# Softmax row maxima subtracted once per block of two key tiles, on four 32-row tiles

## The edit

In 93 blocks (those whose predecessor but one has no projection behind it, the first block excepted) four matmuls of 32 rows each subtract the maxima for both heads and both steps at once, in front of the logits; they start the accumulation that the logits then end. They wait until both exponentials of the block before are done. In the other 67 blocks each step still subtracts its maxima behind its logits, now with two matmuls of 32 rows in place of 64. The maxima and the block pattern are laid out four times over the partitions for this, which takes one more small VectorE copy for each pair.

```diff
     for i in range(4):
-        blk[i, i] = 1.0
-        blk[64 + i, i] = 1.0
+        for r in range(4):
+            blk[32 * r + i, i] = 1.0
...
+        def less_max(B, e, start, stop):
+            pair, b = BLOCKS[B]
+            off = k_tile(pair // NP, 2 * b + e)[1]
+            for h in range(2):
+                r = slice(64 * h + 32 * e, 64 * h + 32 * e + 32)
+                ins = pe.matmul(S_p[e][:, h, off:512], negs[r, :], mneg[pair % 2][r, off:512],
+                                start=start, stop=stop, tile_position=(64 * h + 32 * e, 0))
+            return ins
+
         def logits(g):
...
-            if g >= 2:
+            joint = B > 0 and B - 2 not in FILL
+            if joint and e == 0:
+                pe.wait_ge(e_a, 2 * B)
+                for e2 in range(2):
+                    less_max(B, e2, True, False)
+            elif g >= 2 and not joint:
                 pe.wait_ge(e_a, g - 1)
             if e == 1 and B >= 2 and B - 2 in FILL:
                 evicted(FILL[B - 2])
             for h in range(2):
                 r = slice(64 * h, 64 * h + 64)
-                pe.matmul(S_p[e][:, h, off:512], k_t[r, p % 2, kt * 128:kt * 128 + 128], QA[c % 2][r, p, off:512],
-                          start=True, stop=False, tile_position=(64 * h, 0))
-            for h in range(2):
-                r = slice(64 * h, 64 * h + 64)
-                ins = pe.matmul(S_p[e][:, h, off:512], negs[r, :], mneg[pair % 2][r, off:512],
-                                start=False, stop=True, tile_position=(64 * h, 0))
+                ins = pe.matmul(S_p[e][:, h, off:512], k_t[r, p % 2, kt * 128:kt * 128 + 128], QA[c % 2][r, p, off:512],
+                                start=not joint, stop=joint, tile_position=(64 * h, 0))
+            if not joint:
+                ins = less_max(B, e, False, True)
             ins.then_inc(s_pe, 1)
...
             if kc == c:
                 ve.drain()
-                ve.reduce_max(mx[pair % 2].rearrange("p (h q) -> p h q", h=2)[:, :, qt], t[:, :, 0:w],
-                              axis=AX.X).then_inc(rm_v, 1 if c == 0 else 2)
+                m = mx[pair % 2].rearrange("p (h e q) -> p h e q", h=2, e=2)
+                ins = ve.reduce_max(m[:, :, 0, qt], t[:, :, 0:w], axis=AX.X)
+                if qt == 3:
+                    ve.drain()
+                    ins = ve.tensor_copy(m[:, :, 1, 0:4], m[:, :, 0, 0:4])
+                ins.then_inc(rm_v, 1 if c == 0 else 2)
```

## What the kernel has to compute

```python
def layernorm(x): return (x - mean(x)) / sqrt(var(x) + 1e-5)

xn = layernorm(x)                                  # x: (8, 2048, 1024), fp32
q, k, v = xn @ Wq + bq, xn @ Wk + bk, xn @ Wv + bv # 16 query heads in 4 groups, 4 key heads, 64 wide
logits = einsum('bghnd,bmhd->bghnm', q / 8, k)     # causal mask
out = einsum('bghnm,bmhd->bghnd', softmax(logits), v)
s = (layernorm(out) * ln_g + ln_b) @ Wo + bo
# fp4(): blocks of 16, scale = max|x| / 6, rounded to the E2M1 grid, and back
h = silu(fp4(xn) @ fp4(w_gate).T) * (fp4(xn) @ fp4(w_up).T)   # 2816 wide
g = silu(fp4(h) @ fp4(w_down).T)
return x + s * g
```

## Baseline

| | |
|---|---|
| time, median of 3 (lowest 3307.35) | 3308.84 us |
| the profiled execution's own time | 3304.57 us |
| its span, slowest core (others from 3296.8) | 3302.7 us |
| TensorE busy, matmuls | 3205.2 us, 97% |
| VectorE busy | 1791.7 us, 54% |
| ScalarE busy | 1010.5 us, 31% |
| TensorE's share of the chain that ended last | 91% |
| TensorE busy in 1100 to 1425 us (chunk c = 3) | 317.53 of 325 us |
| ScalarE busy in the same stretch | 192.74 of 325 us |
| mean granted TensorE clock in that stretch | 1.00 |
| idle before TensorE's L722 (transpose of maxima), whole kernel | 1.5 us |

### Its profile

How to read it: one execution, slowest core, us unless ns; L and a number is a source line. 1 busy time by engine, 2 the same in 40 slices (tenths; PEclk the granted TensorE clock), 3 DMA queues, 4 the chain that set the end, 5 groups by cost and what they waited for, 6 DMA issues and landing times.

```text
span 3302.7 us, 38201 instructions; the slowest of 8 cores (3296.8 to 3302.7 us)
## 1 busy us (share of the span) xinstructions
PE 3205.2 (97%) x12172; PEld 1357.2 (41%) x12172; DVE 1791.7 (54%) x3140; ACT 1010.5 (31%) x1329; POOL 154.6 (5%) x269
## 2 busy tenths in 40 slices
PE   7899999999989999999999999999999999999999
PEld 3343333333333333344444444444444444444444
DVE  5676777767776774155366666556666300435000
ACT  2344644665556775422111111111111000111000
POOL 0010100010000000000010001000000000000000
PEclk9999999999999999999999999999999999999999
DMA  5322032101321001114343234541222322223332
GB/s 166 101 73 71 27 105 94 58 26 52 109 77 58 25 32 53 61 60 145 108 147 130 78 120 143 186 137 60 77 79 91 119 97 78 78 69 112 127 115 88
DMA packets 84642, 299.75 MB, mean 91 GB/s; under 512 B 10080, under 2 KB 10464, under 8 KB 79712
## 3 DMA queue, kind: packets, MB, share of 16 engines
q1 hardware_dynamic: 58336, 215.53, 19.5%
q10 hardware_dynamic: 17152, 50.34, 5.0%
q0 software_dynamic: 8960, 31.46, 2.7%
HBM read 241.71 MB, written 55.57 MB: 90 GB/s over the span
## 4 chain that ended last, share of the span: by engine, by line
PE 91%; ACT 3%; issue 2%; DVE 2%; DMA 1%; ACTq 0%; DVEq 0%; SPq 0%
PE ps L882 37%; PE ps L896 18%; PE ps L742 15%; PE ps L785 7%; PE ps L762 6%; PE ps L806 3%; PE ps L713 2%; ACT mem L974 2%; PE ps L766 1%; PE ps L729 1%; ACT mem L1023 0%; DMA mem<-wu 0%; ACT mem L936 0%; DMA wgq<-mem 0%; DMA mem<-wq 0%
## 5 line engine op out<-in xcount | busy, mean ns | idle before, releaser
L882 PE MATMUL ps<-mem 128*128 128x512 f32 x2816 | 1209.5, 592 | 0.0
L882 PEld LDWEIGHTS ps<-mem 128*128 128x128 f32 x2816 | 535.0, 190 | 673.9 <-issue 673.9
L896 PE MATMUL ps<-mem 128*128 128x512 f32 x1408 | 604.8, 592 | 0.0
L742 PE MATMUL ps<-mem 128*128 128x512 f32 x1152 | 518.9, 603 | 12.5 <-DVE mem L1312 10.9
L1013 ACT ACTIVATE mem<-mem 128x1024 bf16<-128x1024 f32 (+2 forms) x156 | 139.7, 896 | 1004.7 <-DVE mem L1185 1004.7
L896 PEld LDWEIGHTS ps<-mem 128*128 128x128 f32 x1408 | 267.5, 190 | 336.7 <-issue 336.7
L742 PEld LDWEIGHTS ps<-mem 128*128 128x128 f32 x1152 | 214.1, 191 | 299.8 <-issue 298.5
L974 ACT ACTIVATE mem<-ps 128x1024 bf16<-128x1024 f32 (+2 forms) x320 | 287.6, 899 | 100.7 <-PE ps L713 89.5
L1453 DVE TENSOR_TENSOR mem<-mem,ps 128x512 f32<-128x512 f32 x88 | 60.6, 688 | 472.0 <-PE ps L882 440.7
L762 PE MATMUL ps<-mem 64*128 64x512 f32 (+3 forms) x1280 | 297.6, 542 | 7.1 <-ACT mem L952 1.8
L1023 ACT ACTIVATE mem<-ps 128x1024 f32<-128x1024 f32 (+1 forms) x320 | 278.3, 902 | 45.8 <-PE ps L766 40.0
(11 more groups left out here) (97 smaller groups left out, 1877.1 us busy)
## 6 DMA issues: line engine op xcount, KB each, us to landing
mem<-wgq SPq DMA_DIRECT2D x88, 512.0 KB, 3.7
mem<-wuq SPq DMA_DIRECT2D x88, 512.0 KB, 4.6
mem<-wdq SPq DMA_DIRECT2D x32, 1408.0 KB, 7.6
mem<-wq ACTq DMA_DIRECT2D x32, 512.0 KB, 3.6
mem<-wo ACTq DMA_DIRECT2D x32, 512.0 KB, 3.8
mem<-wg SPq DMA_DIRECT2D x18, 512.0 KB, 3.7
mem<-wu SPq DMA_DIRECT2D x18, 512.0 KB, 3.7
wgq<-mem SPq DMA_DIRECT2D x18, 512.0 KB, 2.8
```

Of the source, the lines that this page charges most:

```text
L742: ins = pe.matmul(bank, w[:, i, :], src[:, i, :], start=(i == 0), stop=(i == 7))
L882: ins = pe.matmul(S_p[gi % 2][:, w, :], GW[gi % 2][:, w, i, :], XB[c % 2][:, i, :], start=(i == 0), stop=(i == 7))
L896: ins = pe.matmul(o_bank(di), DW[di % 2][:, i, :], hq[G_IX[c] % 2][:, i, :], start=(i == 0), stop=(i == NHC - 1))
```

## A guess before measuring

Prediction: TensorE bounds attention; 35 us behind projections + 10 us joint with scores - 1 us joint without = 44 us, less 6 us absorbed, so 3309 + 38 = 3347 us, range 3310 to 3372.

## On the chip

Change in run time: +0.81%.

The changed kernel takes 3349.62 us (median of four, lowest 3347.3), against 3308.84 before; the ratio is 1.0081, 95% interval 1.0044 to 1.0118. It is slower: by 0.8% (27 us) by this ratio, and by 41 us, 1.2%, from median to median. What sets the two figures apart is not shown here.

What follows compares the result with a forecast made beforehand.

Steps and rivals of the forecast that it cites:

- largest term: In 67 attention blocks behind projections, four tile-shape changes each add 0.52 us (0.10 + 0.21 + 0.10 + 0.11), 35 us.
- What a change costs: On TensorE, switching between 64-row and 32-row tiles costs about 0.10 us into values, 0.21 us into fp32 logits.
- What the joint subtraction saves: Joint blocks: with scores 0.31 us added less 0.18 saved, times 79, 10 us lost; 14 without scores gain about 1 us.
- the earlier wait for both exponentials and the VectorE copy: In attention: the wait costs about nothing, as the score ahead already waits for a later ScalarE copy; the copy is hidden.
- What waits absorb: Part of the 37 us that scores wait for ScalarE's copies in attention absorbs added time; 6 us taken off.

## Review

### Why the prediction was right in its direction and mechanism and wrong in its largest term

**The main cause.** The kernel became slower because TensorE now goes to and fro between 64-row tiles (scores, logits) and 32-row tiles (the subtraction of the maxima), and a change of tile shape holds it up. With the order, the waits and the copy of the change kept, but every subtraction on 64-row tiles, the kernel was as fast as before (ratio 0.9998, 0.9985 to 1.0011). With 32-row tiles and nothing joint it was 1.0141 (1.0121 to 1.0161). The changed kernel's subtractions keep TensorE busy for 33 us less than before, and its attention part takes about 20 us longer (19.3 us on core 5; 19.7 us over all cores when it ran again). The Trainium skill, TensorEngine Tiling (Array Packing), section "Key Properties", says that changing the tiling mode, and not only the tile, drains the engine; the traces here agree that a change holds the engine up, and put a size to it. A weight load that ran 0.43 us ahead of its matmul while both sides had 64 rows now starts together with it; the start comes about 0.10 us later for that, and a group of fp32 logits behind the change takes some 0.10 us more on top.

**What a change costs** was forecast from two other changes of shape, to 128-row column tiles and back, as about 0.10 us into or out of bf16 tiles and 0.21 us into fp32 logits, though no row showed 64 rows next to 32. This held: four changes were to cost 0.52 us in a block, and cost 0.53 us between score and values (2.68 to 3.21 us) where no other wait stood in the way, in the kernel with 32-row subtractions and nothing joint.

**What the joint subtraction saves** held too for the full blocks. With scores, two changes of 0.31 us together against 0.21 us of streaming saved make 0.10 us more, and without scores a small gain was forecast, 1 us over 14 blocks; in the traces blocks of 5.40 us became 5.50 us, and blocks of 5.06 us became 4.96 us. Over all joint blocks the forecast was 10 us lost less 1 us won; measured on core 5, which was free of the low clock told of below, are 6.3 less 0.6 us. Most of the difference is in the 27 periods that subtract for diagonal tiles: little streaming is saved there, so they were to lose most, and they lose 2.0 us together on core 5. That the scores' waits for ScalarE's copies take up the rest there is likely, but no run tested it. That the earlier wait for both exponentials and the VectorE copy cost about nothing held as well: with both kept, and no 32-row tile, the kernel took what it took before.

**The step that failed** is the term for the 67 blocks behind projections: 67 times 0.52 us, 35 us. Measured are 13.6 us on core 5, and 15.7 us over all cores when the kernel ran again. It took all these blocks as bound by TensorE alone, and most are not: in just these blocks the second logits must wait until ScalarE has evicted the projection from their PSUM bank. A block behind a projection in the kernel before, with narrow diagonal tiles (TensorE, core 5), and the one that answers to it after (L776 is L762 of before, L754 is L766, L797 is L785):

```profile
1183.83 0.39 PE L713 MATMUL ps<-mem 64*128 64x512 bf16 x2
1184.05 0.59 PE L762 MATMUL ps<-mem 64*128 64x256 f32 x4
1184.48 0.27 PE L766 MATMUL ps<-mem 64*128 64x256 bf16 x2
1185.24 0.49 PE L762 MATMUL ps<-mem 64*128 64x128 f32 x4 [0.49 <-ACT mem L959]
1185.54 0.25 PE L766 MATMUL ps<-mem 64*128 64x128 bf16 x2
1186.16 0.39 PE L713 MATMUL ps<-mem 64*128 64x512 bf16 x2 [0.37 <-ACT mem L974]
1186.50 1.06 PE L785 MATMUL ps<-mem 128*32 128x512 f32 x8
```

```profile
1205.02 0.39 PE L713 MATMUL ps<-mem 64*128 64x512 bf16 x2
1205.24 0.59 PE L776 MATMUL ps<-mem 64*128 64x256 f32 x4
1205.77 0.28 PE L754 MATMUL ps<-mem 32*128 32x256 bf16 x2
1206.43 0.49 PE L776 MATMUL ps<-mem 64*128 64x128 f32 x4 [0.38 <-ACT mem L971]
1206.86 0.23 PE L754 MATMUL ps<-mem 32*128 32x128 bf16 x2
1207.35 0.39 PE L713 MATMUL ps<-mem 64*128 64x512 bf16 x2 [0.26 <-ACT mem L986]
1207.69 1.06 PE L797 MATMUL ps<-mem 128*32 128x512 f32 x8
```

From score to values it is 2.67 us both times. The changes of shape are there, but they fall into the waits for the eviction (L959, now L971) and for the score copy (L974, now L986), which shrink from 0.49 and 0.37 to 0.38 and 0.26 us. Of the 54 periods behind a K, Q or output projection 15 do not grow at all on core 5, and 28 grow by 0.20 to 0.36 us. In these, 0.52 us are added and part of it is taken up by the same wait, which need not show as idle time: before, the step from the subtraction to the second logits was 0.34 us instead of 0.21 in such a block:

```profile
1251.08 0.38 PE L766 MATMUL ps<-mem 64*128 64x512 bf16 x2
1251.42 1.13 PE L762 MATMUL ps<-mem 64*128 64x512 f32 x4
1252.35 0.41 PE L766 MATMUL ps<-mem 64*128 64x512 bf16 x2
```

After it is 0.32 us, so this step adds nothing in place of 0.11 us; and from these logits to the next subtraction it is 1.06 us after, against 0.93 already before (1251.42 to 1252.35) and 0.86 in blocks free of the wait. Only behind V projections, whose result has half the columns, is the median the full +0.51 us. No run took the eviction's wait away, so that share is read from the traces and not tested. What was tested is that these blocks' whole loss comes from the shape: with the subtraction behind their logits back on 64-row tiles they lose 0.4 us together.

**What waits absorb** was put at 6 us, for the scores' waits alone, whose sum was said to be 37 us for the full-width ones. They did shrink from 62.7 to 55.3 us over all widths, 7.4 us on core 5. The eviction, with only a few us of recorded idle time, was left out of the sum, and it stands in just the blocks with the most changes.

**The time.** That the forecast 3347 us lies so near the median of 3349.62 is luck. Of the 41 us between the medians, about 20 are the change's work (19.3 us in attention on core 5, 19.7 us when the kernel ran again, when it took 3339.4 us beside 3320.2 for the kernel before). Much of the rest goes with the granted clock of 0.81 on several cores in their first 270 us: on core 3, the slowest, the first values matmul comes 6.9 us later and attention lasts 41.5 us longer than before, where core 5 has 4.5 and 19.3 us. No term of the forecast stands for this. That clock began at 50 us on a core whose first changed instruction came at 117 us, and it was not there in the one execution of the kernel run again; but it stood in all three executions of the first comparison (mean clock 0.986 or 0.987 on cores 0 to 3), and its cause stays open. The forecast had 38 us for the shape changes, less what is saved and absorbed, where 20 are shown.

### What to carry to other kernels

Packing small matmuls on more row tiles saves streaming, but each entry into and exit from another tile shape costs 0.10 to 0.21 us here where nothing else is waited for, and one subtraction of 512 columns saves 0.21 us; count the changes of shape in the order in which TensorE meets them, and give neighbours the same shape first. A tile that is unused in part, such as weights of zero for the doubled rows, kept the 64-row shape at no cost that shows here (ratio 0.9998). In adding up per-block costs, ask of each kind of block which wait ends last in it: a wait that leaves only 0.1 us of idle time, or none that is recorded, can still take up nearly half of what is added (0.52 us added, 0.28 us lost, in the commonest block behind a projection here).

### What the runs showed of the hardware that was not expected

A low granted clock need not cover a program or a whole die. In the first profile of after cores 0 and 1 had 0.81 from about 50 us, cores 2 and 3 from 110 us, cores 6 and 7 already in 33 to 90 us, and cores 4 and 5 stayed near theirs, nearly all of it over by 270 us. One stretch of it:

```profile
33.00:90.00 57.00, 56.95 (x141) 31.02 (x140) 31.45 (x49) 15.02 (x19) 6.27 (x8) 0.81 0.30 96
```

This is core 7; before, its clock was 0.95 in the same stretch. The Trainium skill, TensorE: Matmul & The Clock Gate, section "Seeing it yourself", in its note on the peak-current limiter, has 13/16 of full speed for a die once three of its cores run dense matmuls, and for as long as the load lasts. The level agrees (0.81); the extent does not here: it went by pairs of cores, and the feed-forward part, in which TensorE is busy for all of the 1,830 us from 1460 us on, on all eight cores, had a granted clock of 1.00 on each.

And four subtraction matmuls of 512 columns on 32-row tiles into four PSUM banks take no longer than two: 0.32 us from their start to the next logits, in both cases with the change of shape in it.
